# Two merge phases of a two-layer transformer kernel: heads 0 to 13 merged in pieces, the last two heads multiplied straight from the strip sums

## The diff under test

- Heads 0 to 13 are merged in two parts (0-7, 8-13). Denominators and sums are loaded by separate calls in several units, the store of the reciprocals and their widened reload are issued apart, and GpSimd's additions stand in later units; the second part's additions of sums and its scaling come after GpSimd's last unit.
- Heads 14 and 15 are not stored. The copied bank itself (`o_out`, all 128 partitions) is the stationary operand against `w_direct`, which holds the head's 16 weight rows in each of the four strips and a column with a one in each strip's denominator row. VectorE takes the reciprocal of that column per token and adds the scaled row to x.
- The gate is multiplied into the weights once, by GpSimd at u == 11, in place of VectorE's gating of the products. The bias steps move two units later.
- The products are 20 steps, of which 16 (layer 0) or 10 (layer 1) stand between the slots of the last units.
- ScalarE's queue issues the second strip's q/k loads of the first three heads.

```diff
...
-LAST = H - 1
+DIRECT = (H - 2, H - 1)
...
-    PARTS = ((0, 8, 0, 0), (8, 12, 1, 0), (12, LAST, 1, 64))
+    PARTS = ((0, 8, 0), (8, DIRECT[0], 1))
+    STEPS = 20
+    PAIRS = 12
...
+    def load_direct(self, sp, g):
+        if g == 0:
+            sp.wait_ge(self.w_clear, 1)
+        sp.dma_start(self.w_direct[32 * g:32 * g + HD, :, 0:D],
+                     self.w_dram[HD * DIRECT[0]:HD * H, :].rearrange("(h d) n -> d h n", d=HD)).then_inc(self.w_loaded, 16)
+    def store_reciprocals(self, sp, n):
+        lo, hi, c = self.PARTS[n]
+        sp.wait_ge(self.rec_ready[n], 1)
+        sp.dma_start(self.den_dram[lo:hi, :].rearrange("h (c n) -> (h c) n", n=P), self.rec[self.den_rows(n), n, :]).then_inc(self.rec_stored[n], 16)
+    def widen(self, sp, n):
+        lo, hi, c = self.PARTS[n]
+        sp.wait_ge(self.rec_stored[n], 16)
+        if n > 0:
+            sp.wait_ge(self.o_ready[n - 1], 1)
+        sp.dma_start(self.rec_wide[self.rows(n), :],
+                     self.den_dram[lo:hi, :].unsqueeze(1).broadcast_to([hi - lo, HD, T])).then_inc(self.wide_loaded[n], 16)
...
+    def load_den(self, sp, n, lo, hi):
+        first = self.PARTS[n][0]
         for stored in self.o_stored:
             sp.wait_ge(stored, 16 * hi)
         for g in range(4):
-            sp.dma_start(self.den4[self.den_rows(n), g, :],
+            sp.dma_start(self.den4[8 * (lo - first):8 * (hi - first), n, g, :],
                          self.o_dram[lo:hi, 32 * g + HD, :].rearrange("h (c n) -> h c n", n=P)).then_inc(self.den_loaded[n], 16)
-        for g in range(4):
-            sp.dma_start(self.o4[self.rows(n), c, g, :], self.o_dram[lo:hi, 32 * g:32 * g + HD, :]).then_inc(self.sums_loaded[n], 16)
...
+    def load_sums(self, sp, n, lo, hi, strips):
+        first, c = self.PARTS[n][0], self.PARTS[n][2]
+        for stored in self.o_stored:
+            sp.wait_ge(stored, 16 * hi)
+        for g in strips:
+            sp.dma_start(self.o4[HD * (lo - first):HD * (hi - first), c, g, :],
+                         self.o_dram[lo:hi, 32 * g:32 * g + HD, :]).then_inc(self.sums_loaded[n], 16)
...
+        pool.memset(self.w_direct[:, :, 0:D], 0.0).then_inc(self.w_clear, 1)
+        pool.wait_ge(self.w_clear, 1)
+    def gate_weights(self, pool):
+        gate = self.gate.unsqueeze(1).broadcast_to([P, 2, D])
+        pool.wait_ge(self.w_loaded, 80)
+        pool.tensor_tensor(self.w[:, :, :], self.w[:, :, :], gate, ALU.mult).then_inc(self.w_gated, 1)
+        pool.tensor_tensor(self.w_direct[:, :, 0:D], self.w_direct[:, :, 0:D], gate, ALU.mult).then_inc(self.w_gated, 1)
+        pool.wait_ge(self.w_gated, 2)
...
+        for n in range(2):
+            dve.tensor_reduce(self.w_direct[:, n, D:D + 1], by_strip[:, HD:HD + 1, :], AX.X, ALU.add).then_inc(self.sel_ready, 1)
...
+    def is_pair(self, k):
+        return self.PAIRS <= k < self.PAIRS + 4
+    def tile_of(self, k):
+        return k if k < 8 else k - 8 if k < self.PAIRS else k - self.PAIRS
+    def add_out(self, dve, k):
+        bank = k % 4
+        dve.wait_ge(self.out_full, k + 1)
+        if k == 0 and self.bias is not None:
             dve.wait_ge(self.bias_done, 2)
-        if i >= 2:
-            dve.wait_ge(self.x_done, i - 1)
-        add = self.add[:, i % 2, :].rearrange("p (a n) -> p a n", n=D)
-        dve.tensor_tensor(add, self.psum[:, self.out_bank(2 * i), :].rearrange("p (a n) -> p a n", n=D),
-                          self.gate.unsqueeze(1).broadcast_to([P, 2, D]), ALU.mult).then_inc(self.add_done, 1)
-        dve.wait_ge(self.add_done, i + 1)
-        dve.tensor_tensor(self.x[:, 2 * i:2 * i + 2, :], self.x[:, 2 * i:2 * i + 2, :], add, ALU.add).then_inc(self.x_done, 1)
-    def out_bank(self, t):
-        return t // 2 if t < 4 else t // 2 + 2
-    def select_last(self, pe, half):
-        pe.wait_ge(self.o_full, 2 * LAST + half + 1)
-        if half == 0:
-            pe.wait_ge(self.sel_ready, 3)
+        if self.is_pair(k):
+            i = k - self.PAIRS
+            dve.wait_ge(self.out_free, 8 + 2 * i + 2 if i < 2 else 2 * i + 2)
+            dve.tensor_tensor(self.x[:, 2 * i:2 * i + 2, :], self.x[:, 2 * i:2 * i + 2, :],
+                              self.psum[:, bank, :].rearrange("p (a n) -> p a n", n=D), ALU.add).then_inc(self.out_free, 1)
+            return
+        t = self.tile_of(k)
+        dve.reciprocal(self.rec_token[:, k:k + 1], self.psum[:, bank, D:D + 1]).then_inc(self.token_ready, 1)
+        dve.wait_ge(self.token_ready, k + 1 - (4 if k >= self.PAIRS else 0))
+        if k >= 8:
+            dve.wait_ge(self.out_free, t + 1 if k < self.PAIRS else self.PAIRS + t // 2 + 1)
+        dve.scalar_tensor_tensor(self.x[:, t, :], self.psum[:, bank, 0:D], self.rec_token[:, k:k + 1], self.x[:, t, :],
+                                 ALU.mult, ALU.add).then_inc(self.out_free, 1)
...
+    def product(self, pe, k):
...
+        if k == 0:
             pe.wait_ge(self.s1_free, self.chunks)
...
+            pe.wait_ge(self.w_gated, 2)
+            pe.wait_ge(self.sel_ready, 2)
+        if k >= 4:
+            pe.wait_ge(self.out_free, k - 3)
+        if self.is_pair(k):
+            i = k - self.PAIRS
+            if i == 0:
+                for ready in self.o_ready:
+                    pe.wait_ge(ready, 1)
+            deep = self.rows(1)
+            for a in range(2):
+                token, out = slice((2 * i + a) * P, (2 * i + a + 1) * P), self.psum[:, bank, a * D:(a + 1) * D]
+                pe.matmul(out, self.o[:, 0, token], self.w[:, 0, :], start=(a == 0), stop=False)
+                mm = pe.matmul(out, self.o[deep, 1, token], self.w[deep, 1, :], start=False, stop=(a == 1))
+            mm.then_inc(self.out_full, 1)
+            return
+        t, n = self.tile_of(k), int(k >= 8)
+        pe.wait_ge(self.o_full, 2 * DIRECT[n] + t // 4 + 1)
+        pe.matmul(self.psum[:, bank, 0:D + 1], self.o_out[:, 2 * n + t // 4, (t % 4) * P:(t % 4 + 1) * P], self.w_direct[:, n, :],
+                  start=True, stop=True).then_inc(self.out_full, 1)
...
+        self.o_out = sb("o_out", [P, 4, QH], F32)
...
+    def out_buffer(self, u):
+        return u - 2 * DIRECT[0] if u >= 2 * DIRECT[0] else u % 2
+    def steps_after(self, u, g):
+        if self.groups >= 8:
+            s = (u - 2 * DIRECT[1]) * self.groups + g - 6
+            if 0 <= s < 6:
+                return range(2 * s, 2 * s + 2)
+            return range(s + 6, s + 7) if 6 <= s < 10 else range(0)
+        s = (u - 2 * DIRECT[1]) * self.groups + g + 1
+        return range(2 * s, 2 * s + 2) if 0 <= s < 5 else range(0)
...
-            load_q(sp, (0,), q_rows[:, 0, :], k_rows[:, 0, :], 0, self.q_loaded[0])
-            for h in range(1, first_heads):
-                load_q(sp, (0, 1), q_rows[:, h, :], k_rows[:, h, :], h, self.q_loaded[h])
+            for h in range(first_heads):
+                load_q(sp, (0,), q_rows[:, h, :], k_rows[:, h, :], h, self.q_loaded[h])
...
-            for u in range(2 * LAST):
+            for u in range(2 * DIRECT[0]):
...
+                if 2 <= u < 6:
+                    merge.load_direct(sp, u - 2)
                 if u == 16:
-                    merge.load(sp, 0)
-                if u == 20:
+                    merge.load_den(sp, 0, 0, 8)
+                if u in (18, 20):
+                    merge.load_sums(sp, 0, 0, 8, range(u - 18, u - 16))
+                if u == 23:
+                    merge.store_reciprocals(sp, 0)
+                if u == 24:
                     merge.widen(sp, 0)
-                if u == 24:
-                    merge.load(sp, 1)
-                if u == 27:
-                    merge.widen(sp, 1)
-            merge.load(sp, 2)
-            merge.widen(sp, 2)
+                    merge.load_den(sp, 1, 8, 12)
+                if u == 25:
+                    merge.load_sums(sp, 1, 8, 12, range(4))
+            merge.load_den(sp, 1, 12, 14)
+            merge.load_sums(sp, 1, 12, 14, range(4))
+            merge.store_reciprocals(sp, 1)
+            merge.widen(sp, 1)
...
-                if u == 4 and merge.bias is not None:
+                if u == 6 and merge.bias is not None:
                     merge.scale_bias(pool)
-                if u in (6, 7) and merge.bias is not None:
-                    merge.add_bias(pool, u - 6)
-                if u == 18:
+                if u in (8, 9) and merge.bias is not None:
+                    merge.add_bias(pool, u - 8)
+                if u == 11:
+                    merge.gate_weights(pool)
+                if u == 21:
                     merge.add_den(pool, 0)
-                if u == 20:
-                    merge.add_sums(pool, 0, (1, 2))
-                if u == 21:
-                    merge.add_sums(pool, 0, (3,))
-                if u == 23:
+                if 22 <= u < 25:
+                    merge.add_sums(pool, 0, (u - 21,))
+                if u == 26:
                     merge.scale(pool, 0)
-                if u == 25:
+                if u == 29:
```

(175 more changed lines are left out.)

7 lines of the change are left out of this document (removed).

## The program it belongs to

```python
attn = jax.nn.softmax(scores, axis=-1)
out = jnp.einsum('bhqk,khd->bqhd', attn, V).reshape(B, QL, HIDDEN)
x = x + ga * (out @ Wo.T)        # layer 1: x + ga * (out @ Wproj.T + bproj)
```

## Where the time went without the edit

| | us |
|---|---|
| Timed runs, median (lowest to highest) | 2013.04 (2009.97 to 2014.08) |
| Profiled execution, its own time | 2001.37 |
| Its span | 1999.5 |
| PE busy | 1757.2 (88%) |
| DVE busy | 1423.7 (71%) |
| ACT busy | 1091.8 (55%) |
| POOL busy | 509.8 (25%) |
| Granted TensorE clock, mean | 0.915 |
| Last VectorE write of layer 0's attention output ends | 807.04 |
| The same for layer 1 | 1208.45 |

### Profiler output for the unedited kernel

How to read it: one execution, slowest core, us unless ns; L and a number is a source line. 1 busy time by engine, 2 the same in 40 slices (tenths; PEclk the granted TensorE clock), 3 DMA queues, 4 the chain that set the end, 5 groups by cost and what they waited for, 6 DMA issues and landing times. The chain is left out here.

```text
span 1999.5 us, 28186 instructions
## 1 busy us (share of the span) xinstructions
PE 1757.2 (88%) x9884; PEld 1042.1 (52%) x9884; DVE 1423.7 (71%) x1910; ACT 1091.8 (55%) x2169; POOL 509.8 (25%) x524
## 2 busy tenths in 40 slices
PE   4699999999999999467998664999999999769997
PEld 3233333333333333343343223888888888658885
DVE  4589999999999994565897536666666666556666
ACT  0178888888888885233786412545455445324342
POOL 4333344333454500031213202111011110012223
PEclk8689999999999999676998856999999999879998
DMA  3202111113111100202444101000000000023331
GB/s 121 57 27 59 40 40 50 53 44 95 44 53 52 54 20 24 75 16 44 99 99 132 63 26 33 22 9 21 21 13 21 10 19 3 9 75 110 114 116 59
DMA packets 50127, 102.18 MB, mean 51 GB/s; under 512 B 10279, under 2 KB 20471, under 8 KB 48497
## 3 DMA queue, kind: packets, MB, share of 16 engines
q1 hardware_dynamic: 49745, 100.47, 18.0%
q10 hardware_dynamic: 288, 0.49, 0.2%
HBM read 68.19 MB, written 17.01 MB: 43 GB/s over the span
## 5 line engine op out<-in xcount | busy, mean ns | idle before, releaser
L660 DVE TENSOR_REDUCE a_max_part<-psum 128x1 f32<-128x1024 f32 x640 | 752.6, 1218 | 111.6 <-PE psum L549 109.9
L730 ACT ACTIVATE a_probs<-psum 128x512 f32<-128x512 f32 x1280 | 671.3, 601 | 187.5 <-PE psum L600 186.7
L600 PE MATMUL psum<-a_q_max,a_k_rows 51*128 51x512 f32 x1280 | 467.7, 457 | 7.8 <-ACT a_probs L730 6.0
L600 PEld LDWEIGHTS psum<-a_q_max,a_k_rows 51*128 51x128 f32 x1280 | 214.5, 191 | 369.8 <-ACT a_probs L730 297.3
L549 PE MATMUL psum<-a_k_rows,a_q_rows 48*128 48x512 f32 x1280 | 366.1, 485 | 31.5 <-DVE a_max_part L660 12.4
L589 PE MATMUL psum<-a_probs,a_v_ext 128*32 128x512 f32 x2560 | 353.6, 623 | 1.5 <-ACT a_probs L730 1.5
L549 PEld LDWEIGHTS psum<-a_k_rows,a_q_rows 48*128 48x128 f32 x1280 | 158.4, 194 | 110.3 <-DVE a_max_part L660 85.2
L1687 PE MATMUL psum<-high_t_parts,high_gu 128*128 128x512 f32 x600 | 146.5, 394 | 6.8 <-DVE high_t_parts L1781 6.8
L359 POOL TENSOR_TENSOR a_k_rows<-a_k_in,a_k_rows 16x2048 fp32r<-16x2048 f32 x32 | 146.9, 4592 | 2.5
L483 POOL TENSOR_TENSOR a_max_bf<-a_neg_max,a_zeros 128x8 bf16<-128x8 f32 x64 | 14.5, 227 | 470.7 <-issue 408.2
L1392 PE MATMUL psum<-wide_k_t,wide_q_t 128*128 128x512 f32 (+3 forms) x576 | 130.8, 353 | 1.7 <-DVE wide_id_bf L1591 1.7
(11 more groups left out here) (193 smaller groups left out, 2059.7 us busy)
## 6 DMA issues: line engine op xcount, KB each, us to landing
o<-a_o_out SPq DMA_DIRECT2D x60, 256.0 KB, 2.0
a_k_in<-in_k SPq DMA_DIRECT2D x32, 256.0 KB
a_q_rows<-q_high SPq DMA_DIRECT2D x124, 64.0 KB, 2.4
gu_in<-in_w_gu SPq DMA_DIRECT2D x25, 256.0 KB, 2.9
high_cw<-cw SPq DMA_DIRECT2D x24, 256.0 KB, 3.8
a_k_in<-in_k SPq DMA_DIRECT2D x32, 128.0 KB
a_v_in<-in_v SPq DMA_DIRECT2D x16, 256.0 KB, 12.8
a_o<-o SPq DMA_DIRECT2D x8, 512.0 KB
```

Of the source, the lines that this page charges most:

```text
L600: pe.matmul(psum[:, self.bank_of(self.filling(j)), :], k_rows[rows, b, k0:k0 + P], self.q_max[rows, u % 2, :], start=True, stop=True).then ...
L660: dve.tensor_reduce(self.max_part[:, u % 2, c // self.nch, c % self.nch:c % self.nch + 1], psum[:, 2 * (n % 2):2 * (n % 2) + 2, :], AX.XY, ...
L730: act.activation(self.probs[:, p % self.pring, :], psum[:, self.bank_of(self.filling(j)), :], ACT.Exp).then_inc(self.exp_done, 1)
```

## Measured

New time over old: 0.9734, so faster.

| | before | after |
|---|---|---|
| Timed runs, median us (lowest to highest) | 2011.51 (2004.45 to 2014.08) | 1957.14 (1955.13 to 1958.54) |
| Ratio to before, 95% interval | | 0.9734 (0.9707 to 0.9761) |
| Span of the profiled execution, us | 1999.5 | 1954.9 |
| Granted TensorE clock, mean | 0.915 | 0.929 |
| End of layer 1's merge in the trace, us | 1208.45 | 1163.85 |

A forecast was written before the change was run, and what follows sets the result against it. Layer 1's attention was taken to be held up by its own merge: 27 us of stalls, 5 of bias and 24 of tail, less 3 for products, make 53 us off 2013, or 1960 us, between 1944 and 1977.

The forecast's parts named there:

- The sum, 53 us: Whole kernel: 27 + 5 + 24 - 3 = 53 us off 2013, giving 1960 us.
- Layer 0 counts for nothing: Layer 0's merge: little to gain; the tail shrinks by some 5 us, about as much is added between the last slots.
- The bias, 5 us: Layer 1, bias waited for at 968.48 us: moving it two units later takes 5 us off.
- Pieces, 27 us, leaving 10 us of stalls: Layer 1, 1049.54 to 1161.12: earlier loads and later additions cut 37.6 us of stalls to 10, 27 us off.
- I leave 10 us: Layer 1's stalls: 10 us remain for large loads sharing a queue with stores, and for the second part's denominators.
- The end of layer 1, 24 us less 3 for the products between slots: Layer 1's tail falls from 47.3 to 23 us, 24 off; products between the last two units' slots cost 3 us.
- 14 us for its products: Layer 1's tail: 14 us for two early products, 16 of heads 0 to 13 and four direct ones.

## Afterwards

### Why the prediction was right in its sum and wrong in two of its places

The measured time was 1957 us, forecast 1960 with a range of 1944 to 1977. The change made the kernel faster by 54 us, and single steps of it put back or taken alone price that as follows (each kernel by its ratio to the kernel before, timed beside it):

| what | ratio to the kernel before it | us |
|---|---|---|
| bias steps later, first q/k loads shared | 0.9972 of the kernel before | 5.6 |
| heads 14 and 15 straight, weights gated once, merge on its old schedule | 0.9972 to 0.9867 | 21 |
| loads and additions of heads 0 to 13 in pieces | 0.9867 to 0.9734 | 27 |

Each step's ratio is uncertain by about 0.003, so the last two are known to about 8 us; by the medians the last one is 23 us. The traces bear that out: with the old schedule put back, layer 1's merge ends at 1187.00 us; with the pieces, at 1163.85.

**Main cause.** Layer 1's attention no longer waits so long for its own merge, and its end no longer runs through VectorE. In the kernel before, GpSimd stood in additions whose loads had been issued just ahead, TensorE waited for the maxima that GpSimd splits (7.2 and 7.6 us in units 25 and 26), and after the last units a chain of selection matmuls, reciprocals and additions on VectorE left TensorE idle and then at half its clock: 47.3 us from unit 30's copy to the last write, at a mean granted clock of 0.60. After the change that stretch is 16.7 us at 1.00; of the 30.7 us that went, 24.2 also went in a kernel with the straight product and the old merge schedule. The wait in unit 25 of the kernel before, from the load's issue to TensorE:

```profile
1104.91 2.70 SPq L137 DMA_DIRECT2D a_den<-o  x4
...
1109.36 1.49 POOL L163 TENSOR_TENSOR a_den<-a_den 32x128 f32<-32x128 f32 x3 [11.36 <-DMA a_den<-o]
...
1112.10 0.68 PE L576 MATMUL psum<-ident_bf,a_max_bf 128*115 128x128 bf16 x4 [7.17 <-POOL a_max_bf L489]
```

**The sum, 53 us: right in part by luck.** In the two traces the gain is 44.6 us. There the stalls between unit 17's and unit 30's copies shrank by 14 us where I forecast 27, the end by 30.7 where I forecast 24, the products between the slots cost 5.8 where I forecast 3, and 5.5 us went ahead of unit 17: errors in both directions. The remaining 10 us come in only with the medians; a second profiled execution of the kernel before was 7.1 us longer than the first, by its stalls.

**Layer 0 counts for nothing: right.** Its last write moved from 807.04 to 806.47 us. The last two units before the tail, with sixteen products between their slots, took 6.1 us longer, and the tail behind the last copy was 5.6 us shorter.

**The bias, 5 us: the size right, its source not separated.** In the kernel before, with nothing else changed, moving the bias two units later and sharing the first q/k loads between two queues gave 5.6 us (2.6 to 8.6), and unit 4's interval went from 10.6 to 5.70 us. In one execution of the changed kernel with the bias alone put back it was 8.84 us, and TensorE waited 1.57 us for the maxima behind the bias; the shared loads, which I had not counted, may have taken the rest.

**Pieces, 27 us, leaving 10 us of stalls: the price fits, the place and the remainder are wrong.** I had forecast that the 37.6 us of stalls between unit 17's and unit 30's copies would shrink to 10. The failed step is that "I leave 10 us". These 13 intervals, units 17 to 30 for short, took 103.1 us. Without 13 x 5.69 = 74.0 and the 5.8 us of products in units 29 and 30 (8.56 and 7.88 us against 2 x 5.33) there are 23 us of stalls left, 14.1 of them in unit 22 alone. (5.33 us is unit 28 of the kernel before, so the 5.8 us are an estimate.) There the loads of the last two of the four partial sums of heads 0 to 7 were issued 6.5 us behind the copy meant to start them, took 13 us to land beside q/k loads and stores, and found GpSimd already at the addition. That putting the old schedule back costs 27 us all the same has two reasons: with the straight product and the old schedule units 17 to 30 are not 111.6 but 119.1 us, so 16.0 us are won there; and 6.5 us are won behind unit 30, since on the old schedule the scaling of heads 12 and 13 waited 7.80 us for its reciprocals, taken one unit later than in the changed kernel, and TensorE 5.8 us for it. These make 22.5 us; the rest is within the intervals.

**The end of layer 1, 24 us less 3 for the products between slots: near in the net (21 against 24.9 us), both terms too small.** The end fell by 30.7 us and the products cost 5.8. The end was mis-sized mainly because I put 14 us for its products, half way between the full and the low clock, and 5.7 us for the last unit, which took 3.97. In the trace the clock there was 1.00, and TensorE's longest wait ahead of the products was 1.44 us: heads 0 to 13's sixteen products took 7.0 us (1153.58 to 1160.59) and the last four straight ones 1.9, where the kernel before took 20 us for its twenty-four, after 9.51 us of idleness and mostly at half the clock. The Trainium skill, in "TensorE: Matmul & The Clock Gate", section "The HAM clock gate", has the half rate as the default that activity releases. That TensorE, kept busy, ran this end at the full rate agrees with it (1.00 against 0.60). Another run does not: with the additions of heads 0 to 7 two units later, TensorE was busy for 23.8 of 25 us and its clock was 0.50 for most of them.

**The kernel before varies.** Two profiled executions of it differ by 7.1 us, by the stalls of unit 5 and of units 18 to 30. So 44.6 us between the first two traces and 54 us between the medians don't contradict each other: the forecast was read from a trace in which the kernel before stalled less than in the other one, and ran 11.7 us shorter than its timed median then.

**What still stands in the way.** With the additions of heads 0 to 7 two units later the 17 us of stalls around unit 22 went, but the time fell by only 7 us: in the trace TensorE waited 2.88 us, ahead of unit 29's copy, for maxima that GpSimd split only behind its sum of the denominators of heads 8 to 13, and its clock dropped to 0.50 for over 20 us. With these denominators moved behind the maxima too, the clock stayed at 1.00 and units 29 to 31 were 12.0 us shorter, and 8.0 us came back at the end, where TensorE waited 4.84 us for GpSimd's sum of heads 8 to 13 and began at the low clock. The second part's load, addition and scaling is the chain that ends last then. That its load could be started or finished sooner was not tried.

For the large loads around unit 22, the order in one issuing queue and the traffic of 165 GB/s around them may both count. Neither explains the load that ends last: its four calls for heads 12 and 13 (128 KB each) were issued from 1114.35 us on and GpSimd's addition could start only at 1127.24, with little else in flight. The DMA engines' share there, and in the kernel before while four calls for four heads (heads 8 to 11, 256 KB each) were in flight; the last two columns are the share and GB/s:

```profile
1118.00:1127.00 9.00, 7.86 (x38) 3.16 (x36) 4.78 (x14) 4.36 (x9) 0.00 (x0) 1.00 0.13 52
```

```profile
1111.00:1115.00 4.00, 2.90 (x16) 1.19 (x16) 1.38 (x2) 1.63 (x3) 0.81 (x4) 0.50 0.25 99
```

These shares are the busy time of two and of four of the 16 engines, and the rate goes with the number of heads in a call. So a call's shape seems to limit it; calls that cut the same bytes otherwise were not tried.

### What to carry to other kernels

When an engine that works in order serves the critical path and also does side work, ask for each side step whether its load has landed when the engine gets there, not only whether it was issued earlier: here a load of partial sums issued 6.5 us late and an addition reached too soon cost 14 us in one unit. Price a change by putting single parts of it back on the chip; comparing stretches of two traces gave 8.5 us for a part that is worth 23 to 27, because other parts of the change stand in the same stretch. And when a stall is removed, look at what ends next: of 17 us freed in the middle only 7 reached the end, as a short wait was followed by half of TensorE's clock.

### What the runs showed of the hardware

- A wait of 2.88 us of TensorE, with a clock of 1.00 up to it, was followed by a clock of 0.50 that lasted from about 1120 to 1144 us although TensorE was busy for 23.8 of the 25 us from 1121 to 1146. The group of eight value matmuls took 1.93 us there and 1.06 at the full clock, the four records of a pair of straight products 2.08 and 1.13. Without that wait the same units ran at 1.00 and were 12.0 us shorter, so the low clock cost some 9 us more than the wait itself. There is one trace of each.
- Issuing a store of 256 KB took the sync engine 2.37 us once, in the busy stretch, and 0.34 us in the median of all 56; two loads of 512 KB issued at 1067.63 landed by 1080.78, 13 us later, with 0.64 of the DMA engines' time and 165 GB/s from 1062 to 1080 us.
- Four loads of strip sums ran at 99 GB/s and a share of 0.25 of the DMA engines when each held four heads (256 KB), and at 52 GB/s and 0.13 when each held two (128 KB), with almost nothing beside them.
- Two executions of one and the same program differed by 3.7 us in a single unit (9.36 and 5.70 us).
